# Sparse attention layer on one core: attention weights in PSUM, K|V staged in gather slots, and four smaller moves

## The edit

- The bias of K|V is added straight into slots of the gather ring, 16 homes for 16 tiles, in place of a staging ring of four; the own rows of tiles 0 to 2 are thus in place, and only eight slots are zeroed in place of 24.
- The attention weights `wts` are a tile in bank 2 of PSUM, no longer in SBUF. The output projection, which took banks 0 and 2 in turn, uses bank 0 alone.
- The ring of adjacency tiles has five buffers in place of four.
- Tile 0's products and scores are made in two halves, the first after four gathers.
- ScalarE's exponential of item j stands between the second and the third relu step of item j-2, no longer ahead of the first.
- The bias of x is added by ScalarE between the copies of the queries, no longer by VectorE. The scan of tile 5 stands behind the small bias work.

```diff
-ADJ_RING = 4
+ADJ_RING = 5
-STAGE_RING = 4
+TABLE_PARTS = 4
+FIRST = 4
...
-        stage = sb("stage", [P, STAGE_RING, 2 * D])
-        wts = sb("wts", [P, WIDE, H])
+        def kv_home(t):
+            if t < GATH_RING:
+                return gath[:, t, SELF]
+            return gath[:, 1 + (t - GATH_RING) // NBRS, (t - GATH_RING) % NBRS]
...
+        KV_BANK, WO_BANK, CTX_BANK, WTS_BANK, TURN_BANK, FF1_BANK, FF2_BANK = 4, 0, 1, 2, 3, 4, 6
+        wts = bank[WTS_BANK][:, 0:WIDE * H].rearrange("p (s h) -> p s h", h=H)
...
-            for t in range(GATH_RING):
-                load_self(t)
...
-            for t in range(6, 10):
+            for t in range(EARLY, EARLY + ADJ_RING):
                 load_adj(t)
...
-            g.memset(spent, 0.0).then_inc(gath_zeroed, 1)
+            g.memset(gath[:, 0, 0:NBRS], 0.0).then_inc(gath_zeroed, 1)
+            g.memset(gath[:, GATH_RING - 1, NBRS - 1], 0.0).then_inc(gath_zeroed, 1)
...
             def wo_bank(p):
-                return bank[2 * (p % 2)][:, 0:D + 1]
+                return bank[WO_BANK][:, 0:D + 1]
...
             def residual_1(p):
-                if p >= 2:
-                    pe.wait_ge(normed, p - 1)
+                if p >= 1:
+                    pe.wait_ge(normed, p)
+                else:
+                    pe.wait_ge(x_biased, 2)
...
             for t in range(T):
                 q_copy(t)
+                if t % (T // 2) == T // 2 - 1:
+                    act.wait_ge(bias_cols_ready, 1)
+                    half_of_x = slice(t + 1 - T // 2, t + 1)
+                    for k in range(KD):
+                        last = af(xt[:, half_of_x, k], xt[:, half_of_x, k], ACT.Identity, bias=bo_cols[:, k:k + 1])
+                    last.then_inc(x_biased, 1)
...
-                if j < ITEMS:
-                    exponent(j)
...
                 if 0 <= j - 2 < ITEMS:
-                    for a in range(4):
-                        relu(j - 2, a)
+                    relu(j - 2, 0)
+                    relu(j - 2, 1)
+                if j < ITEMS:
+                    exponent(j)
+                if 0 <= j - 2 < ITEMS:
+                    relu(j - 2, 2)
+                    relu(j - 2, 3)
...
             def kv_copy(t):
-                if t >= STAGE_RING:
-                    dve.wait_ge(table_written[r], 16 * (t // STAGE_RING))
                 dve.wait_ge(kv_product, t + 1)
-                v.tensor_tensor(stage[:, r], bank[KV_BANK + t % 4], kv_bias[:], ALU.add).then_inc(kv_staged, 1)
+                v.tensor_tensor(kv_home(t), bank[KV_BANK + t % 4], kv_bias[:], ALU.add).then_inc(kv_staged, 1)
...
-            for i in range(2):
-                half_of_x = slice(i * T // 2, (i + 1) * T // 2)
-                dve.wait_ge(q_product, (i + 1) * T // 2)
-                for k in range(KD):
-                    last = v.tensor_scalar(xt[:, half_of_x, k], xt[:, half_of_x, k], bo_cols[:, k:k + 1], None, ALU.add)
-                last.then_inc(x_biased, 1)
...
+                    if t == 0:
+                        dve.wait_ge(kv_staged, T)
+                        dve.wait_ge(first_gathered, 16 * FIRST)
+                        v.tensor_tensor(prod[:, 0:FIRST], gath[:, 0, 0:FIRST, 0:D], rows.unsqueeze(1).to_broadcast([P, FIRST, D]),
+                                        ALU.mult).then_inc(first_products, 1)
+                        dve.wait_ge(first_products, 1)
+                        v.tensor_reduce(sc[:, 0:FIRST].rearrange("p s h -> p (s h)"),
+                                        prod[:, 0:FIRST].rearrange("p s (h d) -> p (s h) d", d=DK), AX.X, ALU.add)
```

More of the change, by code:

```diff
@@ L187, in build @@
         bank = [psum[:, b] for b in range(8)]
-        KV_BANK, CTX_BANK, TURN_BANK, FF1_BANK, FF2_BANK = 4, 1, 3, 4, 6
+        KV_BANK, WO_BANK, CTX_BANK, WTS_BANK, TURN_BANK, FF1_BANK, FF2_BANK = 4, 0, 1, 2, 3, 4, 6
+        wts = bank[WTS_BANK][:, 0:WIDE * H].rearrange("p (s h) -> p s h", h=H)
         kv_weights_in = sem("kv_weights_in")
@@ L198, in build @@
         adj_in = [sem(f"adj_in{i}") for i in range(ADJ_RING)]
-        table_written = [sem(f"table_written{i}") for i in range(STAGE_RING)]
+        table_written = [sem(f"table_written{i}") for i in range(TABLE_PARTS)]
         self_in = [sem(f"self_in{i}") for i in range(GATH_RING)]
+        first_gathered = sem("first_gathered")
         gathered = [sem(f"gathered{i}") for i in range(GATH_RING)]
@@ L220, in build @@
         masks_ready = sem("masks_ready")
+        first_products = sem("first_products")
         prods_ready = sem("prods_ready")
@@ L374, in _ @@
             load_adj(5)
-            for r in range(STAGE_RING):
-                sp.wait_ge(table_written[r], 16 * T // STAGE_RING)
-            sp.wait_ge(gath_zeroed, 1)
-            for t in range(GATH_RING):
-                load_self(t)
+            for r in range(TABLE_PARTS):
+                sp.wait_ge(table_written[r], 16 * T // TABLE_PARTS)
             sp.dma_start(w1[:], w_1.rearrange("(k p) n -> p k n", p=P)).then_inc(ff_weights_in, 16)
@@ L456, in gather @@
                 for s in slots:
-                    rows_of(gath[:, r, s], kv_table, idx[:, t, s:s + 1], gathered[r])
+                    rows_of(gath[:, r, s], kv_table, idx[:, t, s:s + 1], first_gathered if t == 0 and s < FIRST else gathered[r])
             def long_own():
@@ L487, in scatter @@
                                         bounds_check=N - 1, oob_is_err=False).then_inc(long_stored, 16)
-            pool.wait_ge(gath_zeroed, 1)
-            for r in range(STAGE_RING):
-                wait_alone(pool, table_written[r], 16 * T // STAGE_RING)
+            pool.wait_ge(gath_zeroed, 2)
+            for r in range(TABLE_PARTS):
+                wait_alone(pool, table_written[r], 16 * T // TABLE_PARTS)
             for t in range(GATH_RING):
@@ L796, in write_table @@
                 act.wait_ge(kv_staged, t + 1)
-                act.dma_start(kv_table[bass.ts(t, P), :], stage[:, t % STAGE_RING]).then_inc(table_written[t % STAGE_RING], 16)
+                act.dma_start(kv_table[bass.ts(t, P), :], kv_home(t)).then_inc(table_written[t % TABLE_PARTS], 16)
             def q_copy(t):
@@ L841, in spread_1 @@
             def spread_1(p):
-                rows = bank[2 * (p % 2)]
+                rows = bank[WO_BANK]
                 mean = minus_mean[:, (p + 1) % 2, 0:1]
@@ L884, in normalize @@
                     act.wait_ge(h1_turned, p)
-                af(xn[:], bank[2 * (p % 2)][:, 0:D], ACT.Identity, bias=shift1[:, u:u + 1], scale=rstd[:, u, 0:1]).then_inc(normed, 1)
+                af(xn[:], bank[WO_BANK][:, 0:D], ACT.Identity, bias=shift1[:, u:u + 1], scale=rstd[:, u, 0:1]).then_inc(normed, 1)
             def h1_copy(p):
@@ L994, in kv_copy @@
             def kv_copy(t):
-                r = t % STAGE_RING
                 if t == 0:
                     dve.wait_ge(kv_bias_in, 16)
-                if t >= STAGE_RING:
-                    dve.wait_ge(table_written[r], 16 * (t // STAGE_RING))
                 dve.wait_ge(kv_product, t + 1)
-                v.tensor_tensor(stage[:, r], bank[KV_BANK + t % 4], kv_bias[:], ALU.add).then_inc(kv_staged, 1)
+                v.tensor_tensor(kv_home(t), bank[KV_BANK + t % 4], kv_bias[:], ALU.add).then_inc(kv_staged, 1)
             def scan(t):
@@ L1026, in _ @@
             v.tensor_reduce(wo[:, :, D], wo[:, :, 0:D], AX.X, ALU.add).then_inc(wo_sums_ready, 1)
-            for t in range(5, EARLY):
-                scan(t)
-            masks(0, 0, EARLY)
             dve.wait_ge(biases_turned, 1)
@@ L1033, in _ @@
             v.tensor_tensor(h1_shift[:], ln1_cols[:, KD:2 * KD], b2_cols, ALU.add).then_inc(h1_shift_ready, 1)
-            for i in range(2):
-                half_of_x = slice(i * T // 2, (i + 1) * T // 2)
-                dve.wait_ge(q_product, (i + 1) * T // 2)
-                for k in range(KD):
-                    last = v.tensor_scalar(xt[:, half_of_x, k], xt[:, half_of_x, k], bo_cols[:, k:k + 1], None, ALU.add)
-                last.then_inc(x_biased, 1)
+            for t in range(5, EARLY):
+                scan(t)
+            masks(0, 0, EARLY)
             def fold_b1():
@@ L1057, in products @@
                     r = t % GATH_RING
-                    dve.wait_ge(gathered[r], 16 * NBRS * (t // GATH_RING + 1))
-                    dve.wait_ge(self_in[r], 16 * (t // GATH_RING + 1))
+                    late = FIRST if r == 0 else 0
+                    if t >= GATH_RING:
+                        dve.wait_ge(self_in[r], 16 * (t // GATH_RING))
                     dve.wait_ge(q_done, t + 1)
                     rows = q[:, t]
+                    if t == 0:
[6 more added lines that the diff above has]
+                                        prod[:, 0:FIRST].rearrange("p s (h d) -> p (s h) d", d=DK), AX.X, ALU.add)
+                    dve.wait_ge(gathered[r], 16 * (NBRS * (t // GATH_RING + 1) - late))
+                    if t == 0:
```

(9 more changed lines are left out.)

## The program it belongs to

```python
mask = adj + eye(n)                       # n = 2048, some 4 neighbours in a row
q, k, v = h @ Wq.T + bq, h @ Wk.T + bk, h @ Wv.T + bv     # 256 wide, 8 heads of 32
scores = einsum('nhd,mhd->hnm', q, k) / sqrt(32)
attn = softmax(where(mask == 0, -1e9, scores))
ctx = einsum('hnm,mhd->nhd', attn, v)
h1 = layer_norm(h + ctx @ Wo.T + bo)
h2 = layer_norm(h1 + relu(h1 @ W1.T + b1) @ W2.T + b2)    # 1024 hidden
```

## Where the time went without the edit

| | before |
|---|---|
| median of 3 runs | 311.59 us |
| the profiled execution: its time, its span | 309.32 us, 307.1 us |
| TensorE busy | 253.6 us (83%) |
| VectorE busy | 232.4 us (76%) |
| GpSimd busy | 197.6 us (64%) |
| ScalarE busy | 156.1 us (51%) |
| mean granted clock of TensorE | 0.917 |
| chain that ended last | TensorE 33%, VectorE 31%, GpSimd 15%, issue 13% |
| row sums of x on TensorE, a piece of that chain | 51.78 to 62.45 us |
| the gathers of K\|V of tiles (L446, 112 of them) | 154.4 us, mean 1379 ns |

### Profiler output for the unedited kernel

One profiled execution on the slowest core, in us unless ns is written; L12 is line 12 of the kernel. 1 busy time (PEld: TensorE's weight loads), 2 busy tenths in 40 slices (PEclk: granted clock), 3 DMA queues, 4 the chain that ended last, 5 costly groups with the idle time before them and its releaser, 6 DMA issues.

```text
span 307.1 us, 4770 instructions
## 1 busy us (share of the span) xinstructions
PE 253.6 (83%) x1548; PEld 217.0 (71%) x1548; DVE 232.4 (76%) x345; ACT 156.1 (51%) x470; POOL 197.6 (64%) x154
## 2 busy tenths in 40 slices
PE   2999999939479998978989998990999770999880
PEld 1444578929378897877979897990899660899770
DVE  0696961599899999999999999959966929963111
ACT  1054345035477785776846546641564632355651
POOL 6570047887888888788888888888887878100011
PEclk9999999557599999999999999997799996699995
DMA  7999969998879774444535324361544214100000
GB/s 235 350 401 402 356 206 347 374 386 307 279 234 270 239 237 105 126 109 100 157 111 146 98 95 132 92 249 46 158 141 116 74 32 121 28 2 20 17 17 16
DMA packets 31528, 53.23 MB, mean 173 GB/s; under 512 B 6953, under 2 KB 12717, under 8 KB 31387
## 3 DMA queue, kind: packets, MB, share of 16 engines
q1 hardware_dynamic: 18248, 28.20, 27.7%
q0 software_dynamic: 10528, 19.98, 21.9%
q10 hardware_dynamic: 2726, 4.73, 4.1%
HBM read 61.49 MB, written 6.42 MB: 221 GB/s over the span
## 4 chain that ended last, share of the span: by engine, by line
PE 33%; DVE 31%; POOL 15%; issue 13%; DMA 3%; ACT 2%; POOLq 1%; DVEq 0%; ACTq 0%
PE psum L549 10%; DVE sc L1075 7%; DVE prod L1068 7%; POOL gath L446 7%; POOL adj_ring L446 7%; PE psum L625 6%; DVE idx L1008 5%; PE psum L564 5%; PE psum L537 4%; PE psum L612 4%; PE psum L594 3%; DVE pv L1119 2%; DMA xt<-in_x_t_dram 2%; DVE outs L1154 1%; PE psum L602 1%
## 5 line engine op out<-in xcount | busy, mean ns | idle before, releaser
L446 POOL DMA_INDIRECT gath<-kv_table,idx x112 | 154.4, 1379 | 54.7 <-issue 54.7
L625 PE MATMUL psum<-w,hid 128*128 128x256 f32 x272 | 67.5, 405 | 22.1 <-ACT hid L824 22.1
L625 PEld LDWEIGHTS psum<-w,hid 128*128 128x128 f32 x272 | 53.8, 203 | 31.5 <-ACT hid L824 23.6
L612 PE MATMUL psum<-h_t,w 128*128 128x128 f32 x544 | 67.3, 276 | 0.9 <-ACT h_t L892 0.9
L612 PEld LDWEIGHTS psum<-h_t,w 128*128 128x128 f32 x544 | 65.0, 192 | 2.1 <-ACT h_t L892 1.1
L594 PE MATMUL psum<-eye,pv 128*128 128x128 f32 x288 | 37.6, 289 | 12.8 <-DVE pv L1119 12.8
L594 PEld LDWEIGHTS psum<-eye,pv 128*128 128x128 f32 x288 | 34.7, 151 | 14.7 <-issue 9.1
L793 ACT ACTIVATE squares<-adj_ring,minus_half 128x2048 f16<-128x2048 int32 x16 | 32.0, 1997 | 23.0 <-DVE stage L1001 17.7
L1068 DVE TENSOR_TENSOR prod<-gath,q 128x2048 f32<-128x2048 f32 x16 | 36.6, 2290 | 6.9 <-DMA gath<-kv_table,idx 6.9
L1075 DVE TENSOR_REDUCE sc<-prod 128x64 f32<-128x2048 f32 x18 | 41.1, 2286 | 0.6
L1119 DVE TENSOR_TENSOR pv<-gath,wts 128x2048 f32<-128x2048 f32 x16 | 36.7, 2292 | 1.9 <-DVE wts L1110 0.5
(11 more groups left out here) (135 smaller groups left out, 302.2 us busy)
## 6 DMA issues: line engine op xcount, KB each, us to landing
adj_ring<-in_adj_dram SPq DMA_DIRECT2D x64, 256.0 KB, 8.5
kv_table<-stage ACTq DMA_DIRECT2D x16, 256.0 KB, 5.6
gath<-kv_table SPq DMA_DIRECT2D x16, 256.0 KB, 3.3
w<-in_w_dram SPq DMA_DIRECT2D x2, 1024.0 KB, 10.4
out_dram<-outs SPq DMA_DIRECT2D x15, 128.0 KB, 3.0
gath<-kv_table,idx POOLq DMA_INDIRECT x112, 3.9
xt<-in_x_t_dram SPq DMA_DIRECT2D x3, 512.0 KB, 9.5
wkvq<-in_w_kvq_dram SPq DMA_DIRECT2D x1, 512.0 KB, 4.7
```

The source lines that it names most:

```text
L446: pool.indirect_dma_start(dst, None, table, bass.IndirectOffsetOnAxis(ap=ids, axis=0), bounds_check=N - 1, oob_is_err=False).then_inc(done ...
L612: last = mm(bank[FF1_BANK + f // HALF_FB][:, bass.ts(f % HALF_FB, P)], w1[:, k, bass.ts(f, P)], h1_t[:, k], start=f % HALF_FB == 0 and k = ...
L625: last = mm(dst, hid[:, f], w2[:, f], start=False, stop=f == FB - 1, skip_group_check=True)
```

## Forecast, written ahead of the run

VectorE's chain of waits was taken as the bound, with GpSimd behind it; 311.6 us less the late waits of 3.0, 6.2 and 3.3 us, 12.5 in sum, gave 299.1. Predicted 299 us, range 293 to 305.

## Timing with the edit

The edit saved 4.6% of the run time.

The kernel after took 296.71 us (median of 4 runs, 294.59 to 298.21), the kernel before 311.17 us (4 runs, 310.09 to 312.73): ratio 0.954, 95% interval 0.949 to 0.959. The profiled execution took 296.67 us with a span of 294.8 us, 12.3 us less than the span before.

The account below looks back on a forecast made before the run.

Parts of the forecast that it names:

- The row that the forecast of the gather rested on: Profile row of a 0.48 us operation reading PSUM inside a 0.99 us gather, against 2.51 us beside the weighing from SBUF.
- the stall would go: GpSimd's gathers beside the weighing: weights in PSUM free about 1.5 us per item, over 20 us by item 14.
- The read of the bottleneck: VectorE carries most of the chain; GpSimd, never waiting over 0.31 us between gathers, falls behind, and VectorE pays late.
- All three late waits: VectorE's waits for the long list's adjacency rows, its K|V rows and tile 14: 3.0, 6.2 and 3.3 us, all saved.
- GpSimd's 20 us: Time freed on GpSimd by item 14 with weights in PSUM, over 20 us, more than VectorE's late waits.
- its waits for the ring of gather slots: Once freed, GpSimd would wait for its ring instead, at no cost.
- ScalarE's order: Relus ahead of the exponential let TensorE start item 13's second layer while item 15 is awaited, so TensorE is not next limit.
- The price put on the move: The exponential, up to 1 us later, may cost items without a scan 0.1 to 0.3 us each.
- The start: Almost no gain at tile 0: its exponential stays behind the row sums, until 62.45 us, and a 2.2 us check.

## Afterwards

### Why the prediction came out right, and which of its terms did not

The prediction was 299 us, in a range of 293 to 305; 296.7 us were measured.

**Main cause.** The attention weights in PSUM took away a stall of GpSimd. In the kernel before, 15 of the 16 tiles' weighings (the product of V with the weights, 2.29 us on VectorE) held up a gather by 1.0 to 2.1 us each, 24 us in sum. In the kernel after none does: the gather at the same place fell from 2.51 to 0.99 us, and the mean gather from 1379 to 1193 ns. With this part alone the kernel took 297.0 us against 311.7; with every part but this one it took 309.7 us. The rows with more than seven neighbours, item 15, cost GpSimd 18 extra gathers, from 197 us on in the kernel before; it has no slack there, and the kernel before paid for the backlog in three waits of VectorE of 12.5 us. With the weights in SBUF but two of seven gathers left out, VectorE reached the products of item 15's second part 159.0 us after those of item 2, with the weights in PSUM alone after 159.3 us, before after 171.0 us. That shows the way of the gain: to 0.3 us it goes through GpSimd's backlog.

The Trainium skill, page "SBUF — State Buffer", section "SBUF: two separate sides", says that VectorE and GpSimd share one pair of SBUF ports, held as an exclusive lock for a whole instruction, and names VectorE operations in a two-port mode, or with two SBUF inputs against a GpSimd operation that reads SBUF. If a gather counts as such an operation, the stall goes by that rule when one input moves to PSUM, and the trace agrees (2.51 to 0.99 us). The trace does not bear out that the later of the two always waits: a weighing that starts 0.65 us into a gather takes its 2.29 us all the same, and the gather its 1.00 us.

**The row that the forecast of the gather rested on did not show it.** The prediction took from a 0.48 us operation with an input in PSUM, lying inside a gather of 0.99 us, that such an operation leaves the gather alone. But that operation starts 0.57 us into the gather, and a gather already under way is not held up by the weighing either. The gather ahead of the one of 2.51 us, in the kernel before, shows it: the weighing starts at 117.35 us, 0.65 us into it.

```profile
116.70 1.00 POOL L446 DMA_INDIRECT gath<-kv_table,idx  x1 [0.30 <-issue]
```

That the stall would go was therefore a good guess, and the size, 1.5 us per item and over 20 us in all, was right.

**The read of the bottleneck held.** The chain of the kernel before put 31% on VectorE and 15% on GpSimd, but GpSimd never waited over 0.31 us between its gathers. The prediction took this, not the shares, as the sign that GpSimd was behind, and the late waits as the price.

**All three late waits were counted in full, 12.5 us; 10.4 us came.** A wait of 2.1 us for the long rows stayed. The step that failed is that GpSimd's 20 us, being more than the late waits, would clear them all, and that its waits for the ring of gather slots would cost nothing. GpSimd overtook, stood for its ring for 15.1 us until 156 us, and only what it was spared after that shortened the backlog. With one of seven gathers left out, 20.8 us fewer on paper, the kernel before gained just 5 us (305.7 against 311.0), for the same reason: GpSimd stood for its ring for 27.6 us until 160.5 us, and VectorE still waited 4.8 us.

**A term was missing, 2.0 us, and by luck it made up for it.** In the kernel before, TensorE started its sums of item 15 2.1 us after the weighing had ended (267.77 against 265.66 us), since it had stood 9.1 us for relus that stood behind an exponential that stood behind VectorE's wait, and then ran the second layer of item 13 at a granted clock of 0.55 (6.69 us for 16 matmuls, which take 3.46 us at 1.00). After, it starts 0.15 us behind the weighing. So 10.4 and 2.0 make 12.4 us, where the sum had 12.5 us from the late waits alone. Of the 2.0 us, 1.3 come with the weights in PSUM alone, where TensorE is 0.8 us late.

**ScalarE's order was given a worth that it does not have.** The relus ahead of the exponential were to keep TensorE from being the next limit. With the exponential back in its old place the kernel took 295.9 us, as fast as with it moved. TensorE is then 0.8 us late and not 0.15 us, but the weighing ends 1.4 us earlier. The price put on the move, 0.1 to 0.3 us per item, was too low at two items: VectorE waited 0.9 and 1.9 us for the exponential of items 13 and 14, where with the old order it waits 3.3 us more for the roots of the norms (7.3 us in all, with the new order 4.0 us).

**The start gave nothing, as said.** Tile 0's exponential stayed behind the row sums of x on TensorE and a check on ScalarE; VectorE's part of tile 0 was done earlier and waited 4.5 us for it. The weighing of tile 0 starts at 65.72 us, before at 65.81 us.

**The medians differ by 14.5 us, the profiled executions by 12.3 us.** The execution profiled before was 1.9 us faster than its median. Runs of the kernel before spread from 307.6 to 314.6 us, and the longer ones have the lower mean granted clock (0.925 in the shortest, 0.897 in the longest). That the rest of the difference is this spread is argued, not shown.

### What to carry to other kernels

- Look for an engine that never waits, not for the one with the largest share of the chain: its backlog is paid later, as waits of others, and here with extra work of its own that came late.
- Where GpSimd gathers beside VectorE, the number of SBUF inputs of VectorE's long operations is a cost of GpSimd. A small broadcast operand in PSUM cost VectorE nothing here (2.29 us either way).
- Time spared on an engine counts only from the last moment at which its ring stops it. Add up the spared time from there, and not from the start.

### What the runs showed of the hardware

- A gather on GpSimd takes 1.00 us beside a VectorE reduction or index search over 2048 elements with one SBUF input. One that starts while a two-input operation of 2.29 us in SBUF runs takes 1.9 to 3.1 us. It ends 0.87 us after that operation (in the kernel before at 120.51 us, the weighing at 119.64 us), so almost all of its work starts only then. From 56 us on, this holds for 239 such gathers in the ten profiled executions (0.86 to 0.89 us). Beside the weighing with its weights in PSUM 89 gathers took 0.99 to 1.01 us.
- It is the order of the starts that decides: a gather that started 0.65 us before the weighing took 1.00 us. In five cases the operation had started at most 0.04 us before the gather; the gather took 1.00 us, and in the kernel before VectorE's operation took 2.36 us in place of 2.29 us.
- The Trainium skill, page "SBUF — State Buffer", section "A bandwidth-pool intuition that's wrong (but worth ruling out)", has a DMA issued from GpSimd beside a VectorE copy blocked until about 115 ns after VectorE's end. Here a gather beside a two-input operation ends 0.87 us after it.
- TensorE's clock near 72 us took two forms. 32 small matmuls ran 3.7 to 3.9 us in seven of the ten profiled executions, where the clock came back to 2.4 GHz for a while (granted 0.70 to 0.72 on the mean from 72 to 90 us), and 6.83 us in three, where it stayed at 1.2 GHz (granted 0.50 until 90 us). In two of these the engine had waited until 68.9 us, 0.8 us longer than in the kernel before; in the third until 68.0 us, no longer than the others. One form costs 3 to 4 us against the other, and what picks it was not found.
- The end of a program can take 5 to 6 us more: the SyncE queue waited 1.9 us for TensorE's queue in eight of the ten profiled executions, 6.7 and 8.0 us in two with gathers left out. All work had been issued by then. The cause was not looked for.
